# A flamingo-style cross-attention and mixture-of-experts block: splitting of the fourth weight chunk, factor parts and the entry into attention rearranged

### Which function is being tuned?

```python
def attention(x, ctx):                     # x: 8x112x512 (normalised), ctx: 8x375x512
    q = (x @ wq).reshape(B, L, 16, 128);  k = (x @ wk).reshape(B, L, 4, 128);  v = (x @ wv).reshape(B, L, 4, 128)
    q = rope(rms_norm(q, q_norm_w));      k = rope(rms_norm(k, k_norm_w))
    k_ctx = rms_norm((ctx @ wk_ctx).reshape(B, T, 4, 128), k_norm_w)
    v_ctx = (ctx @ wv_ctx).reshape(B, T, 4, 128)
    k_full, v_full = concat([k_ctx, k]), concat([v_ctx, v])      # 375 + 112 keys
    probs = softmax(q @ k_full.T / sqrt(128) + causal_mask_on_the_last_112)
    return (probs @ v_full).reshape(B, L, 2048) @ wo
x = x + tanh(g_xattn) * attention(layernorm(x), ctx)
x = x + tanh(g_ffn) * (shared_mlp(layernorm(x)) + top2_of_8_experts(layernorm(x)))
```

### Which lines change?

The split of chunk 3's weights leaves the second tile of chunk 2 and goes to the end of chunk 1, on ScalarE and on VectorE; the scaling of the last two key tiles goes behind the first two squares of chunk 2. The last chunk's factors are made from tiles 0 to 2, 3 and 4, and 5 and 6 (before: 0 to 3 and 4 to 6), the last part behind the first context tile's key factors. The second value tile of batch 0 is projected in the first block, into bank 3. In attention all four turns of keys and the turn of q come first and no longer wait for a value tile or for the value padding; the third value tile, and the next batch's first key tile, follow the second head. The context of batch 1 is loaded in the first block, and the load of the own values goes behind those of factors and mask.

```diff
@@ -61,7 +61,7 @@
     return i // 2 + (i % 2) * NEVEN
 
 
-FIRST_BANKS = (5, 6, 7, 4)
+FIRST_PIECES = {("k", 0): 4, ("k", 1): 5, ("k", 2): 6, ("v", 0): 7, ("v", 1): 3}
 
 
 def constants():
@@ -214,7 +214,7 @@
 
     NCH = NQ + 2
     NPB = 4
-    NSPLIT = 4
+    PARTS = {3: (0, 3), 5: (3, 5)}
     with ExitStack() as ctx:
         def sb(name, shape, dt=F32):
             return ctx.enter_context(nc.sbuf_tensor(name, shape, dt))
@@ -261,7 +261,7 @@
         q_ss, q_r, tanh_s = sem("q_ss"), sem("q_r"), sem("tanh_s")
         w0_in, k_squared = [sem(f"first_w_in{kt}") for kt in range(KT)], sem("k_squared")
         cbank, tbank = banks[0:NPB], banks[NPB:NPB + 2]
-        early = [banks[i] for i in FIRST_BANKS]
+        early = {p: banks[i] for p, i in FIRST_PIECES.items()}
 
         def over_chunks(body):
 
@@ -306,7 +306,7 @@
                     sp.dma_start(c["gates"][:, i:i + 1], io[name].partition_broadcast(128)).then_inc(consts_in, 16)
 
                 def store_factors(i):
-                    sp.wait_ge(q_r, i + 1 if i < NQ - 1 else NQ + 1)
+                    sp.wait_ge(q_r, i + 1 if i < NQ - 1 else NQ + 2)
                     sp.dma_start(scratch["rq"].rearrange("(t p) h -> p t h", p=128)[:, :, i * REP:(i + 1) * REP], rq[i % 2][:]).then_inc(rq_out[i], 16)
 
                 def chunk(m, par, k, kind):
@@ -330,6 +330,8 @@
                         if m >= 3 and t == 2:
                             store_factors(m - 3)
                 over_chunks(chunk)(sp)
+                sp.wait_ge(tiles["ctx_los"], NCT)
+                load_ctx(sp, io, tiles, 1)
                 store_factors(NQ - 1)
                 sp.dma_start(tiles["k_tok"][0:L, NCT, :, :], scratch["k"][at(0, L), :].rearrange("l (h d) -> l h d", h=NKV)).then_inc(tiles["kself_in"], 16)
 
@@ -378,10 +380,11 @@
                             nc.gpsimd.tensor_scalar(ssk[:, t, :], ss[0][:, t, :], 1.0 / HD, EPS_RMS, ALU.mult, ALU.add).then_inc(k_ss, 1)
                             pool.wait_ge(k_ss, t + 1)
                             nc.gpsimd.tensor_tensor(rk[:, t, :], ssk[:, t, :], c["neghalf"][:, 0:4], ALU.pow).then_inc(k_r, 1)
+                        elif m == NCH - 1:
+                            if t in PARTS:
+                                factors(m, par, *PARTS[t])
                         elif t == NTT - 1:
-                            factors(m, par, NSPLIT if m == NCH - 1 else 0, NTT)
-                        elif m == NCH - 1 and t == NSPLIT:
-                            factors(m, par, 0, NSPLIT)
+                            factors(m, par, 0, NTT)
                     if kind == "k":
                         pool.wait_ge(k_ss, NTT)
                         pool.sem_inc(sums_read, 1)
@@ -396,6 +399,8 @@
                     nc.gpsimd.tensor_scalar(csr[:], css[:, t, :], 1.0 / HD, EPS_RMS, ALU.mult, ALU.add).then_inc(tiles["cadded"], 1)
                     pool.wait_ge(tiles["cadded"], t + 1)
                     nc.gpsimd.tensor_tensor(crk[:, t, :], csr[:], c["neghalf"][0:CR, 0:NKV], ALU.pow).then_inc(tiles["cpowered"], 1)
+                    if t == 0:
+                        factors(NCH - 1, (NCH - 1) % 2, 5, NTT)
 
             def weight_dst(m, par, hi):
                 if isinstance(m, int) and m >= NCH:
@@ -440,7 +445,7 @@
                         buf = (par + t) % 2
                         if m == 0 and 1 <= t < NTT - 1:
                             xt(t + 1)
-                        if t == (2 if m == 0 else 1):
+                        if m != 2 and t == (2 if m == 0 else 1):
                             weight(m + 1, 1 - par, k + par)
                         if m == NCH - 1 and t == 3:
                             weight(m + 2, par, k + 1)
@@ -451,9 +456,13 @@
                         act.wait_ge(proj, m * NTT + t + 1)
                         src = heads(cbank[t % NPB][:])
                         if kind == "q":
+                            if m == 2 and t == 0:
+                                act.wait_ge(k_squared, 4 * NTT)
                             if not (m == 2 and t < 2):
                                 act.wait_ge(summed, (m - 2) * NTT + t - 1)
                             nc.scalar.activation(sq[buf][:], src, ACT.Square).then_inc(squared, 1)
+                            if m == 2 and t < 2:
+                                k_scale(NTT - 2 + t)
                         elif kind == "k":
                             if t >= 2:
                                 act.wait_ge(k_squared, 4 * (t - 1))
@@ -466,15 +475,14 @@
                                 act.wait_ge(rows_out[buf], before(k, par, t) * 16)
                             nc.scalar.activation(ko[buf][:], src, ACT.Copy).then_inc(v_fin, 1)
                     if kind == "k":
-                        k_scale(NTT - 2)
-                        k_scale(NTT - 1)
+                        weight(m + 2, par, k + 1)
 
                 over_chunks(chunk)(act)
                 for t in range(NCT):
                     act.wait_ge(tiles["kproj"], t + 1)
                     if t:
                         act.wait_ge(tiles["csummed"], t)
-                    nc.scalar.activation(tiles["csq"][:], heads(early[t][0:CR, :]), ACT.Square).then_inc(tiles["csquared"], 1)
+                    nc.scalar.activation(tiles["csq"][:], heads(early["k", t][0:CR, :]), ACT.Square).then_inc(tiles["csquared"], 1)
                 act.wait_ge(consts_in, 7 * 16)
                 nc.scalar.activation(c["tanhg"][:], c["gates"][:], ACT.Tanh).then_inc(tanh_s, 1)
 
@@ -533,7 +541,7 @@
 
                     def scale(t):
                         dve.wait_ge(tiles["cpowered"], t + 1)
-                        nc.vector.tensor_tensor(tiles["k_tok"][:, t, :, :], heads(early[t][0:CR, :]),
+                        nc.vector.tensor_tensor(tiles["k_tok"][:, t, :, :], heads(early["k", t][0:CR, :]),
                                                 crk[:, t, :].unsqueeze(2).broadcast_to([CR, NKV, HD]), ALU.mult).then_inc(tiles["kscaled"], 1)
 
                     for t in range(NCT):
@@ -587,6 +595,8 @@
                         if t == 0:
                             dve.wait_ge(sums_read, max(m - 2, 1))
                         nc.vector.tensor_reduce(ss[par][:, t, :], sq[buf][:], AX.X, ALU.add).then_inc(summed, 1)
+                    if kind == "k":
+                        weight(m + 2, par)
 
                 over_chunks(chunk)(dve)
                 context_keys()
@@ -639,9 +649,11 @@
                 over_chunks(chunk)(pe)
 
                 pe.wait_ge(wlo, NCH + 1 + KT)
-                for n, bank in enumerate(early):
-                    i, t = (0, n) if n < NCT else (1, n - NCT)
+                for (kind, t), bank in early.items():
+                    i = 0 if kind == "k" else 1
                     pe.wait_ge(tiles["ctx_los"], t + 1)
+                    if (kind, t) == ("v", 1):
+                        pe.wait_ge(mul_b, NQ * NTT * 2 + NTT * 2)
                     for kt in range(KT):
                         mm = mm3(nc, bank[0:CR, :], tiles["parts"][t][0][:, kt, :], tiles["parts"][t][1][:, kt, :],
                                  wch[:, kt, i, :], wcl[:, kt, i, :], kt == 0, kt == KT - 1)
@@ -704,8 +716,11 @@
         order = [p for at_head in pieces.values() for p in at_head]
         users = [p for p in order if p[0] != "c"]
 
-        users0 = [("v", 0), ("t", 0), ("t", 1), ("t", 2), ("v", 1), ("t", NCT), ("v", 2)]
-        first_bank = dict(zip(users0, (FIRST_BANKS[NCT], 2, 3, 5, 0, 6, 7)))
+        pieces0 = {0: [("c", 0)], 1: [("c", 1), ("k", 0)], 2: [("c", 2)], **{h: pieces[h] for h in pieces if h > 2}}
+        turns0 = [("t", 0), ("t", 1), ("t", 2), ("t", NCT)]
+        values0 = {0: [("v", 0)], 1: [("v", 1), ("v", 2)]}
+        users0 = turns0 + values0[0] + values0[1]
+        first_bank = {**dict(zip(turns0, (0, 1, 5, 6))), **FIRST_PIECES, ("v", 2): 2}
         assert len(users) % 2 == 0
 
         def turns(b):
@@ -722,19 +737,20 @@
 
         def schedule(eng, start, first_q, step, piece, tail, ready=lambda: None):
             start()
-            for p in users0[:6]:
+            for p in turns0:
                 piece(0, 0, *p)
             first_q()
-            for p in users0[6:]:
-                piece(0, 0, *p)
             ready()
 
             def batch(b, par, k):
                 for g in range(NKV):
                     for h in range(REP):
                         step(b, par, k, g, h)
+                        if b == 0 and g == 0:
+                            for p in values0.get(h, []):
+                                piece(0, 0, *p)
                         if not is_last(b):
-                            for p in pieces.get(g * REP + h, []):
+                            for p in (pieces0 if b == 0 else pieces).get(g * REP + h, []):
                                 piece(b + 1, 1 - par, *p)
 
             over_batches(eng, batch)
@@ -765,9 +781,9 @@
                     first = q[0][:].rearrange("l (m d) -> l m d", m=NQ)
```

(15 more changed lines are left out.)

### What did one profiled run look like?

How to read it: one execution, slowest core, us unless ns; L and a number is a source line. 1 busy time by engine, 2 the same in 40 slices (tenths; PEclk the granted TensorE clock), 3 DMA queues, 4 the chain that set the end, 5 groups by cost and what they waited for, 6 DMA issues and landing times. The chain is left out here.

```text
span 887.0 us, 13025 instructions
## 1 busy us (share of the span) xinstructions
PE 849.6 (96%) x4371; PEld 715.9 (81%) x4371; DVE 615.2 (69%) x1238; ACT 477.6 (54%) x901; POOL 355.9 (40%) x423
## 2 busy tenths in 40 slices
PE   7999998899999999999999988799999999999998
PEld 5787886788888888888888876688789888999975
DVE  6559895667767677766676873534359599999955
ACT  4472342556666566565666764312141588888840
POOL 2276777535353453435353330000001365554333
PEclk9999998999999999999999999899999999999999
DMA  8235433421113121221300027644131535222325
GB/s 298 108 117 195 163 121 114 141 74 56 53 44 96 42 85 56 57 83 47 84 23 21 21 80 225 172 131 137 76 126 58 169 104 185 75 72 72 137 91 195
DMA packets 70626, 93.20 MB, mean 105 GB/s; under 512 B 31024, under 2 KB 46112, under 8 KB 68512
## 3 DMA queue, kind: packets, MB, share of 16 engines
q1 hardware_dynamic: 60704, 72.42, 25.8%
q0 software_dynamic: 8848, 18.11, 6.6%
q10 hardware_dynamic: 1008, 1.84, 0.5%
HBM read 102.63 MB, written 27.58 MB: 147 GB/s over the span
## 5 line engine op out<-in xcount | busy, mean ns | idle before, releaser
L859 POOL TENSOR_SCALAR probs<-probs,row_inv 112x487 f32<-112x487 f32 x128 | 86.4, 687 | 162.9 <-DVE row_inv L988 162.9
L925 ACT ACTIVATE probs<-bank,neg_bias,rq 112x487 f32<-112x487 f32 x128 | 96.9, 757 | 65.7 <-DVE neg_bias L1004 65.5
L995 DVE CUSTOM_DVE_ANT_0 bank<-bank,mask 112x487 f32<-112x487 f32 x128 | 85.2, 665 | 5.0 <-PE bank L195 4.1
L978 DVE TENSOR_TENSOR p_t_lo<-bank,p_t_hi 125x448 fp32r<-125x448 f32 x128 | 79.0, 617 | 11.5 <-ACT p_t_hi L902 10.0
L902 ACT ACTIVATE p_t_hi<-bank 125x448 fp32r<-125x448 f32 x128 | 69.1, 540 | 19.8 <-PE bank L1081 19.8
L193 PE MATMUL bank<-wctx_hi,ctx_t_hi 128*125 128x512 f32 x192 | 78.5, 409 | 0.7 <-DVE k_tok L946 0.7
L194 PE MATMUL bank<-wctx_lo,ctx_t_hi 128*125 128x512 f32 x192 | 76.3, 398 | 0.0
L1081 PEld LDWEIGHTS bank<-ident,probs 112*125 112x125 f32 x512 | 72.0, 188 | 5.3
L195 PE MATMUL bank<-wctx_hi,ctx_t_lo 128*125 128x512 f32 x192 | 76.2, 397 | 0.0
L1081 PE MATMUL bank<-ident,probs 112*125 112x112 f32 x512 | 74.4, 271 | 0.0
L1836 DVE TENSOR_TENSOR expert_up_lo<-expert_raw,expert_up_hi 128x1408 fp32r<-128x1408 f32 x42 | 67.9, 1617 | 3.9 <-ACT expert_up_hi L1617 3.9
(11 more groups left out here) (252 smaller groups left out, 2289.3 us busy)
## 6 DMA issues: line engine op xcount, KB each, us to landing
wraw<-in_wqkv SPq DMA_DIRECT2D x7, 1024.0 KB, 5.5
q_roped<-q_out SPq DMA_DIRECT2D x28, 256.0 KB, 2.1
attn_t<-o_t SPq DMA_DIRECT2D x32, 224.0 KB, 2.4
q_tok<-q_roped SPq DMA_DIRECT2D x7, 896.0 KB, 5.6
ctx_raw<-in_ctxt SPq DMA_DIRECT2D x8, 750.0 KB, 4.7
expert_rows<-wo_raw SPq DMA_DIRECT2D x21, 256.0 KB, 2.0
expert_raw<-attn_t SPq DMA_DIRECT2D x3, 1024.0 KB, 6.3
up_raw<-in_sw SPq DMA_DIRECT2D x5, 512.0 KB, 6.8
```

What stands on the lines that cost most here:

```text
L859: nc.gpsimd.tensor_scalar(p[:, 0:NKEY], p[:, 0:NKEY], ri[:, col:col + 1], 1.0, ALU.mult, ALU.mult).then_inc(normed, 1)
L925: nc.scalar.activation(Pm[(g % 2) * REP + h][:, 0:NKEY], sbank[h % 2][0:L, 0:NKEY], ACT.Exp, bias=nb[:, col:col + 1], scale=c["rq"][:, bas ...
L978: nc.vector.tensor_tensor(pT[g % 2][1][:, :, h * L:(h + 1) * L], pbank[h % 2][0:CR, 0:NKT * L].rearrange("r (t l) -> r t l", t=NKT), f32(p ...
L995: nc.vector.tensor_tensor_reduce(out=scores, in0=scores, in1=mask[:], scale=1.0, scalar=MASKED, op0=ALU.add, op1=ALU.max, accum_out=mx[:, ...
```

### How fast was the old version?

| What | Value |
|---|---|
| Time, median of 3 runs | 891.86 us (891.61 to 892.08) |
| The profiled execution's own time | 888.96 us |
| Its span | 887.0 us, mean granted clock 0.988 |
| TensorE matmul busy | 849.6 us, 96% |
| VectorE, ScalarE, GpSimd busy | 615.2, 477.6, 355.9 us |
| TensorE busy from 60.0 to 144.6 us | 82.91 of 84.60 us |
| TensorE busy from 155 to 185 us | 27.44 of 30.00 us |
| TensorE busy from 185 to 300 us | 114.46 of 115.00 us |
| Last early context tile (twelve matmuls) | first starts at 142.03 us, last ends at 144.97 us |
| Scores of the first two heads | start at 158.77 us |
| First turn of probabilities | starts at 166.36 us |

### What was predicted before the run?

TensorE was taken to bound both places, so gains there stay. Minus 1.7 us in chunk 2, 1.2 us at the entry into attention and 0.3 us from the earlier context load sum to minus 3.2 us: 888.6 us, range 885.5 to 891.4.

### What happened to the run time?

Change in run time: +0.33%.

| | before | changed |
|---|---|---|
| Median | 891.42 us (885.98 to 894.52, 14 runs) | 894.26 us (891.52 to 897.11, 14 runs) |
| Ratio to before, 95% interval | 1 | 1.0033 (1.0018 to 1.0047) |
| Profiled execution, span | 888.96, 887.0 us | 894.99, 893.2 us |
| First turn of probabilities starts | 166.36 us | 171.72 us |
| From there to the end of the span | 720.6 us | 721.5 us |

The kernel became slower: 3.3 parts in a thousand, about 3 us. The last two rows of the table say where: the two profiled executions differ by 6.2 us, and 5.4 us of it is there when TensorE turns (transposes) the first probabilities. (The profiled execution of before was one of its faster ones, so 6.2 us is more than the median shows.)

The account below looks back on a forecast made before the run.

Parts of the forecast that it names:

- 1.2 us gained: Entry into attention: net gain counted there, minus 1.2 us, after the next batch's key tile limits the earlier scores.
- Minus 1.7 us in chunk 2: Chunk 2: the split moves into VectorE's idle time, tile 1's products come about 3 us earlier, TensorE's 1.69 us wait goes.
- The first block still ends about where it did: Entry into attention: GpSimd's chain keeps its length; the second value tile's twelve matmuls, some 2.8 us, fill most of the gap.
- The first q lands near 152.9 us: Entry into attention: q rows issued at 149.4 us; turning and splitting take 1.8 us, first scores near 154.8 instead of 158.77.
- The third value tile fills the wait for the first exponential: Entry into attention, at the first exponential: the third value tile fills TensorE's 1.54 us wait.
- The next batch's key tile ahead of the third head delays the first probabilities: Attention: its norm precedes normalising the first probabilities, whose first turn comes near 165.2 us instead of 166.36.
- The low clock probably only moves: Entry into attention: the stretch with granted clock 0.67, between the levels of 1.2 and 2.4 GHz, probably only moves.
- What is gained stays: Both places: TensorE bounds them and gains there stay; behind 185 us it is busy 114.46 of 115.00 us.
- minus 0.3 us for the earlier load of the next batch's context: Context load: loading it earlier gains 0.3 us.
- The strongest way to the other side: 147 to 155 us: repeated gaps lower the clock later, normalisation 3 to 4 us later, ending near 892.5; slower: 0.06.

### Why was the prediction wrong?

The forecast was 888.6 us with a range of 885.5 to 891.4 us, a gain of 3.2 us; measured was 894.26 us, 0.33% slower than before (interval 0.18 to 0.47%). The main cause is the order of the work at the entry into attention, in two places: TensorE's second turn (transposition) of q stood ahead of projections that could have covered the landing of q, and TensorE waited 2.71 us for it; and the next batch's key tile stood ahead of the third head, so that TensorE waited 2.33 us for the first probabilities. With both moved back, and all else of the change kept, the kernel took 887.42 us, ratio 0.9956 (0.9938 to 0.9974) to the kernel before; with the entire old entry it took 886.95 us, ratio 0.9959 (0.9942 to 0.9975). The rest of the change (weights split earlier, factors in three parts, the second value tile in the first block, loads and padding reordered) thus makes the kernel 0.4% faster, and the entry cost 0.7 to 0.8%.

The forecast was 3.2 us faster and the ratio gives 2.9 us slower, so 6.1 us were missed. An estimate from the runs' ratios: 2.4 us for the wait for q, which the forecast had at nothing; 1.8 us for the key tile, which it priced at 2.8 us (four microseconds of earlier scores against 1.2 us gained) and which cost 4.6 us; 1.1 us in chunk 2; the rest, some 0.8 us, is not placed.

Point by point:

- Minus 1.7 us in chunk 2 (the first chunk of q), since the split of the weights moves into idle time and the wait goes. Right mechanism, wrong size. The low part of the weights was written at 59.38 us instead of 64.84, and the wait of 1.69 us went. But the last two key tiles are now scaled later, the weight load behind their stores was issued at 64.72 us instead of 62.86, and the first q store right behind it, at 65.20 us; the slowest q store took 5.9 us to land instead of 3.0. GpSimd waited 3.42 us for a store, VectorE 2.75 us for GpSimd, TensorE 1.12 us for VectorE. Won were 0.57 us.
- The first block still ends about where it did, and the second value tile fills most of the gap of 3.66 us ahead of the turns of keys. Held in part: the last key tile was scaled by 148.97 us instead of 148.30, 0.67 us later, and TensorE had got to its last projections earlier, so that 2.17 us of the gap were left.
- The first q lands near 152.9 us, first scores near 154.8 us. Held: 152.78 and 155.13 us.
- The third value tile fills the wait for the first exponential. This step failed. Between the second head's scores and that tile stands the turn of the second group's q. Before the change TensorE came to it at 160.08 us and the data had landed by 157.75 us; the prediction moved the scores 4 us earlier and put the wait for this operand at nothing. With the forecast's own date of 154.8 us and 1.3 us for the scores, TensorE would have come there near 156.1 us, ahead of even the old landing. In the changed kernel q landed at 160.5 us, so TensorE stood for 2.71 us with 24 matmuls of projections queued behind. Moving only this turn behind the projections gave 891.81 us, ratio 1.0006 (0.9995 to 1.0017), 2.7 parts in a thousand under the changed kernel. The Trainium skill, "TensorE: Matmul & The Clock Gate", section "Step-by-step: what each phase is for", says that only weight loads are pulled ahead and "The MATMULs themselves stay in program order"; the trace agrees, as no projection started in those 2.71 us.
- The next batch's key tile ahead of the third head delays the first probabilities, to 165.2 us. Right in kind, with the date off by 6.5 us: 171.72 us. VectorE summed the key tile's squares at 168.73 us, took the third head's maximum behind it and the first reciprocal at 169.91 us; GpSimd took the key tile's power until 170.93 us and normalised only then, and TensorE waited 2.33 us. Moving the key tile back alone gave 890.83 us, ratio 0.9981 (0.9963 to 0.9999). That is 5.2 parts in a thousand under the changed kernel, 4.6 us, the larger of the two costs: without it the change would have been faster than before, and without the wait for q alone it would have been level. The prediction counted it as a limit on a gain when it was a loss.
- The low clock probably only moves. Wrong in size, in the profiled execution: the granted clock was 0.50 from 149.9 to 163.4 us, while before it was 0.50 from 147.0 to 153.7 us, and the same turns, scores and projections took some 3.6 us longer up to the first turn of probabilities. It is not the main cause: with the two pieces of work moved back the scores still ran at 1.2 GHz, with the low clock up to 159.7 us, and the loss was gone. With the gaps filled by matmuls of no use the clock held at 1.00 up to 166 us and the kernel still took 895.82 us, ratio 1.0053; but those matmuls also kept TensorE some 1.6 us past the landing of q. What the clock alone costs in the median stays open.
- What is gained stays. Held, and it holds for losses too: from the first turn of probabilities to the end were 720.6 us before and 721.5 us in the changed kernel.
- The minus 0.3 us for the earlier load of the next batch's context was not measured by itself.
- The strongest way to the other side, a low clock over the scores and projections that ends near 892.5 us, happened, but with the waits on top of it, and was given too small a chance with too small a price.

Left open: whether batch 1's loads slow batch 0's q, and with it how much of the wait for q is there in executions that were not profiled. With those loads held back q landed 6.0 us after issue instead of 8.6, but it also landed in 6.3 us with them in place, and the median time did not move clear of its interval (892.77 us, ratio 1.0026, 1.0010 to 1.0043).

### What carries over to other kernels?

When a change lets an engine reach its work earlier, go through every operand that the engine meets in that stretch and ask when it lands, not only those that it waited for before: here a wait of zero had 2.3 us to spare, and the scores moved 3.6 us. Put work whose data are there ahead of an instruction that waits for a transfer, and put the next stage's extras behind the first step of the present stage's own chain. Date a step by adding up all that stands ahead of it in its engine's order; then sum the gaps before and after.

### What did the runs show of the hardware?

- Much the same gap ahead of the same sixteen turns of keys was followed by a fall of the clock to 1.2 GHz in some executions and not in others: behind gaps of 2.17, 2.18 and 2.10 us they took 3.03, 2.62 and 2.15 us, behind gaps of 2.18, 2.07 and 2.07 us they took 1.85, 1.86 and 1.85 us. The Trainium skill, "TensorE: Matmul & The Clock Gate", section "What's actually happening", calls the number of slow matmuls at a kernel's start "run-variable". No run here tests the start; the traces show a like variation for the fall.
- Broken-up work went with a long low stretch in one execution and with none in another. The changed kernel had 13.5 us at 0.50, with TensorE's matmuls busy for 8.98 us of it, against 6.7 us at 0.50 around one gap of 3.66 us in the kernel before; with the old entry put back TensorE stood for 2.07, 1.85 and 1.39 us within 12 us, and the clock stayed at 1.00.
- A load of 672 KB, the rest of q, took 5.8 us from issue to landing in the kernel before, 8.6 us in the changed one, and 6.3, 6.7, 7.1, 7.5 and 8.2 us in five kernels with the changed one's loads.
- GpSimd's power took 1.01 us for 4 columns, 1.65 for 8, 2.28 for 12 and 4.80 for 28: near 0.16 us a column and 0.4 us fixed, so that a part more costs some 0.4 us.
